# Cross-attention on one core: rows of the output weights requested over three iterations, both parts of x made on GpSimd, the last output parts one place forward

## The chip, the cores and the metric

One core of a Trainium2 chip runs the whole kernel. The metric is the device time of one execution in microseconds (us); the median of three runs before the change is 877.15 us (875.67 to 877.79).

## The reference, cut to what matters

A cross-attention layer with two sets of keys: 120 text tokens and 8 image-prompt tokens, of which a mask made from boxes lets through some. Four batches of 2048 rows, 640 features, 20 heads of 32.

```python
q = split_heads(hidden_states @ w_q, 20)
k, v = split_heads(text @ w_k, 20), split_heads(text @ w_v, 20)
out_text = merge_heads(sdpa(q, k, v))
k_ip, v_ip = split_heads(ip_h @ w_k_ip, 20), split_heads(ip_h @ w_v_ip, 20)
out_ip = merge_heads(sdpa(q, k_ip, v_ip, mask=mask_ip))
out = (out_text + out_ip) @ w_out + b_out
out = out + hidden_states
```

## The kernel before

Everything is fp32. A large product is made of three matmuls on two parts of each operand: the high part is the rounded number, the low part is what the rounding left out. So each of x, the weights, q and the attention result is split into `_hi` (a copy with rounding) and `_lo` (a subtraction).

The 8192 rows are cut into 16 tiles of 512 rows. A **unit** is one tile and one of five groups of four heads, so there are 80 units; unit u belongs to tile u // 5. After a preparation that makes keys, values and mask, every engine walks through the same 83 iterations, written out by hand, and only semaphores keep the engines together. In iteration i the stages stand at different units:

- TensorE: `project(i)` (15 matmuls of 512 columns into `q_bank`), `output(i - 8)` (15 matmuls into the single bank `o_bank`), `value(i - 3)` (32 small matmuls from `by_key`) and `score(i)` (48 small matmuls into `s_bank`). Iterations 0 to 3 make the rest of the values instead of an output. The five output parts of the last tile (`ending`) are made in iterations 81 and 82 and after them.
- VectorE: reads the scores of unit i - 1 (a maximum for each row and head), transposes the two halves of unit i - 2 (`turn`), splits q of unit i between the two halves, reads output i - 8 with bias and residual (`finish`), makes the reciprocals of unit i - 1, splits the output weights (`wo_low`, iterations 6 and 7), and makes the low part of attention unit i - 3 (`att_low`).
- ScalarE: 16 exponentials of unit i - 1 and a small one for the image tokens, the high part of x for a later tile (`split_x`), the high part of the output weights (`split_wo`, iterations 6 and 7: rows 0 to 2, then 3 and 4), the high part of attention unit i - 3 (`att_high`).
- GpSimd: scales the probabilities of unit i - 2 (`scale_probs`: one small and two large multiplications), subtracts the row maximum for the image tokens (`ip_shift`), and makes the low part of x (`x_low`). Of five iterations one has no piece of x, three have one and the fifth has two.
- SyncE: issues every DMA from one queue, in its own order: the eight moves `by_key<-blocks` of unit i - 2, at i = 4 all five rows of the output weights, then x for the split of iteration i + 1, keys and values of the next batch, the store of output i - 8 and the residual two outputs later. `x_raw` has two places.

The scores of unit u may be overwritten only when all exponentials of unit u - 1 are through (`exp_done`), since `s_bank` is there once. An output may be overwritten only when `finish` has read it (`out_done`), since `o_bank` is there once.

Of the kernel before, what the change touches and what calls it, by code (L numbers as in the profile page):

```python
# [47 lines left out]
def attention(nc, ctx, xT, ctxT, boxes, gx, gy, ident, wq, wk, wv, wkip, wvip, wo, bo, outT):  # L48
# [7 lines left out]
    def sem(name):  # L56
        return ctx.enter_context(nc.semaphore(name))
# [93 lines left out]
    kt_hi_done, kt_lo_done, v_mm, v_read, mask_step = (  # L151
        sem("kt_hi_done"), sem("kt_lo_done"), sem("v_mm"), sem("v_read"), sem("mask_step"))

    v_rest_mm, v_rest_read, v_rest_stored, wo_loaded = sem("v_rest_mm"), sem("v_rest_read"), sem("v_rest_stored"), sem("wo_loaded")
    kt_stored, v_stored, first_keys = sem("kt_stored"), sem("v_stored"), sem("first_keys")

    x_loaded = [sem(f"x_loaded{i}") for i in range(2)]
# [45 lines left out]

    def by_row_tile(bank):
        return bank[:, :, 0:W // 2].rearrange("p a (r x) -> p a r x", r=RT)

    def ending_bank(m):
        return s_bank[:, m, :] if m < J else o_bank[:, :]
# [22 lines left out]
    with nc.Block() as block:  # L231

        @block.sync
        def _(sp):
# [48 lines left out]
                sp.wait_ge(v_rest_read, b + 1)  # L283
                sp.dma_start(v_d[0:TEXT, b, HALF:], v_sb[:, b, :]).then_inc(v_rest_stored, 16)

            def load_wo():

                sp.wait_ge(v_rest_read, B)
                for k in range(G):
                    sp.dma_start(wo_raw[:, k, :], wo[k * P:(k + 1) * P, :]).then_inc(wo_loaded, 16)  # L290

            def load_x(c):
                t, k = divmod(c, G)
# [50 lines left out]
            for i in range(LAST):  # L344
                if 0 <= i - 1 < B:
                    keep_rest(i - 1)
                if i == 1:
                    load_values(0)
                if is_unit(i - TURNED):
                    move_blocks(i - TURNED)  # L350
                if i == B:
                    load_wo()
                if i == OUT - 2:

                    sp.wait_ge(v_rest_stored, 16 * B)
                    for p in range(2):
                        load_residual(p)
                for c in split_at(i + 1):
                    load_x(c)
                b, rest = divmod(i, G * TPB)  # L360
                if is_unit(i) and b + 1 < B and rest >= G * (TPB - 1):
                    load_keys(b + 1, rest - G * (TPB - 1))
                if rest == G and b + 1 < B:
                    load_values(b + 1)
                if is_unit(i - OUT):
                    store(i - OUT)
                    if i - OUT + 2 < ENDING:
                        load_residual(i - OUT + 2)
                if i == UNITS + 1:

                    sp.wait_ge(x_lo_done, UNITS)
                    sp.wait_ge(pv_mm, UNITS - 1)
                    for m in range(G):
                        sp.dma_start(ending_residual(m), xT[m * P:(m + 1) * P, -W:]).then_inc(ending_loaded, 16)
# [8 lines left out]
        def _(pe):  # L383
# [166 lines left out]
            for i in range(LAST):  # L550
                if is_unit(i):
                    project(i)
                if i == 0:
                    make_v_ip()
                if i < B:
                    rest_of_values(i)
                if is_unit(i - OUT) and i - OUT < ENDING:
                    output(i - OUT)
                if i == LAST - 2:

                    pe.wait_ge(exp_done, J * UNITS)
                    for k in range(2):
                        for m in range(J):
                            ending(k, m)
                elif i == LAST - 1:
                    for k in range(2, G - 1):
                        pe.wait_ge(att_lo_done, ENDING + k + 1)
                        for m in range(J):
                            ending(k, m)
                    pe.wait_ge(out_done, ENDING)  # L570
                    for k in range(G - 1):
                        ending(k, J)
                if is_unit(i - VALUED):
                    value(i - VALUED)
                if is_unit(i):
                    score(i)
# [5 lines left out]
        def _(act):  # L582
# [60 lines left out]
                nc.scalar.activation(x_hi[:, c, :], raw_place("x", c)[:, 0:W], ACT.Copy).then_inc(x_hi_done, 1)  # L643

            def split_wo(k):
                act.wait_ge(wo_loaded, 16 * G)
                nc.scalar.activation(wo_hi[:, k, :], wo_raw[:, k, :], ACT.Copy).then_inc(wo_hi_done, 1)

            def split_x(c):
                act.wait_ge(x_loaded[c % 2], 16 * ((c - G) // 2 + 1))  # L650
                if c >= XRING:

                    old = c - XRING
                    if old % G < G - 1:
                        act.wait_ge(x_used, (G - 1) * (old // G) + old % G + 1)
                    else:
                        act.wait_ge(q_mm, G * (old // G) + G)
                nc.scalar.activation(x_hi[:, c % XRING, :], x_raw[:, c % 2, :], ACT.Copy).then_inc(x_hi_done, 1)  # L658

            def exps(u, j):  # L660
                act.wait_ge(scores_read, 2 * u + j // 2 + 1)
# [26 lines left out]
            for i in range(LAST):  # L688
                s = i - SCORED
                if is_unit(s):  # L690
                    for j in range(J):
                        exps(s, j)
                    ip_exps(s)
                for c in split_at(i):
                    split_x(c)
                for k in wo_at(i):
                    split_wo(k)
                if is_unit(i - VALUED):
# [3 lines left out]
        def _(dve):  # L702
# [150 lines left out]
            for i in range(LAST):  # L853
# [10 lines left out]
                    turn(r, 1)  # L864
                if i < B:
                    read_rest(i)
                if is_unit(i - OUT):
                    finish(i - OUT)
                if is_unit(s):
                    reciprocals(s)  # L870
                for k in wo_at(i):
# [10 lines left out]
        def _(pool):  # L882
# [17 lines left out]
                                            shares[:, slot, 0, 8 * half:8 * half + 8].unsqueeze(2).to_broadcast([P, 8, TEXT]),  # L900
                                            ALU.mult).then_inc(scaled, 1)

            def x_low(c):
                pool.wait_ge(x_hi_done, c + 1)
                nc.gpsimd.tensor_tensor(x_lo[:, c % XRING, :], x_raw[:, c % 2, :], x_hi[:, c % XRING, :].bitcast(F32),  # L905
                                        ALU.subtract).then_inc(x_lo_done, 1)
# [12 lines left out]
            for i in range(LAST):  # L919
# [2 lines left out]
                if is_unit(i - SCORED):  # L922
                    ip_shift(i - SCORED)
                for c in split_at(i):
                    x_low(c)


# [35 lines left out]
```

## Time and profile before

| | |
|---|---|
| median of three runs | 877.15 us |
| profiled execution, its own time | 874.9 us |
| span in that execution | 872.9 us |
| TensorE matmul busy | 848.0 us (97%) |
| VectorE, ScalarE, GpSimd busy | 713.9, 580.2, 458.1 us |
| mean granted TensorE clock | 0.986 |
| chain that ended last | TensorE 90%, VectorE 4%, ScalarE 2%, DMA 2% |

Busy time of TensorE contains the overlap of pipelined matmuls, so the share of 97% alone says little; the chain of work that ended last says which engine the end waited for. The span falls into a preparation up to about 64 us, an opening up to iteration 8 in which no output is made yet, a steady part, and an ending from iteration 80 on in which no projection is left.

### The profile page before, as it was taken

Reading aid. Unit: us, or ns where it says so; the run is one execution under the profiler, and the core shown is the slowest. Engines: PE = TensorE matmul, PEld = TensorE weight load, DVE = VectorE, ACT = ScalarE, POOL = GpSimd, SP = SyncE. Lnnn points to the kernel's source line nnn. Section 1 sums busy time; section 2 is a strip of 40 time slices with the busy share of each in tenths; the row PEclk is TensorE's granted clock in tenths of the full one; section 3 lists DMA queues with packets and bytes.
Section 4 is the critical chain, followed back from the end, with each engine's and each line's share of the span. In section 5 each row is a group of like instructions: output and inputs, shape, how many; then the busy total and the mean of one; then the engine's idle time right before and its main releaser. Section 6 shows DMA issues by size and latency. Waiting matters only on the chain.

```text
span 872.9 us, 25421 instructions
## 1 busy us (share of the span) xinstructions
PE 848.0 (97%) x9274; PEld 663.7 (76%) x9274; DVE 713.9 (82%) x1137; ACT 580.2 (66%) x2849; POOL 458.1 (52%) x412
## 2 busy tenths in 40 slices
PE   7899888999999999999999999999999999999997
PEld 6798766777777777777777777777777777777775
DVE  4576888888888888888888888888888888888862
ACT  5425766777677767767776777677667767776640
POOL 5303655555664565566555655655565556555530
PEclk9999878999999999999999999999999999999999
DMA  9893794777887878777877887777777778687675
GB/s 317 258 325 93 173 234 111 195 205 185 204 223 184 202 200 211 182 195 188 218 201 193 210 204 204 184 197 195 202 204 185 201 192 206 163 219 170 166 182 181
DMA packets 83667, 173.74 MB, mean 199 GB/s; under 512 B 17272, under 2 KB 25688, under 8 KB 83288
## 3 DMA queue, kind: packets, MB, share of 16 engines
q1 hardware_dynamic: 83544, 172.14, 75.5%
q8 instruction: 73, 1.20, 0.6%
q14 instruction: 50, 0.41, 0.2%
HBM read 62.63 MB, written 24.90 MB: 100 GB/s over the span
## 4 chain that ended last, share of the span: by engine, by line
PE 90%; DVE 4%; ACT 2%; DMA 2%; SPq 1%; issue 1%; DVEq 0%; ACTq 0%
PE s_bank L502 13%; PE q_bank L476 12%; PE q_bank L477 10%; PE q_bank L478 10%; PE o_bank L534 9%; PE o_bank L535 9%; PE o_bank L536 9%; PE pv_bank L518 9%; ACT probs L666 1%; SPq L333 1%; DVE top L801 1%; DVE wq_lo L767 1%; PE s_bank L393 1%; DMA raw<-wkip 1%; DMA by_key<-blocks 1%
## 5 line engine op out<-in xcount | busy, mean ns | idle before, releaser
L666 ACT ACTIVATE probs<-s_bank,top 128x120 f32<-128x120 f32 x1280 | 439.5, 397 | 182.8 <-DVE ip_s L803 182.8
L666 ACT ACTIVATION_READ_ACCUMULATOR probs<-s_bank,top 128x1 f32 x1280 | 311.7, 243 | 0.0
L899 POOL TENSOR_TENSOR probs<-probs,shares 128x960 f32<-128x960 f32 x160 | 285.2, 1805 | 0.0
L905 POOL TENSOR_TENSOR x_lo<-x_raw,x_hi 128x512 fp32r<-128x512 f32 x75 | 95.3, 1280 | 251.3 <-ACT x_hi L658 251.3
L827 DVE STREAM_TRANSPOSE blocks<-probs 128x1024 f32<-128x1024 f32 x160 | 197.7, 1236 | 2.4 <-POOL probs L899 2.2
L801 DVE TENSOR_REDUCE top<-s_bank 128x8 f32<-128x960 f32 x160 | 184.5, 1153 | 10.7 <-PE s_bank L502 2.3
L476 PE MATMUL q_bank<-x_lo,wq_hi 128*128 128x512 f32 x400 | 169.0, 422 | 0.0
L477 PE MATMUL q_bank<-x_hi,wq_lo 128*128 128x512 f32 x400 | 160.4, 401 | 0.0
L478 PE MATMUL q_bank<-x_hi,wq_hi 128*128 128x512 f32 x400 | 160.3, 401 | 0.0
L502 PEld LDWEIGHTS s_bank<-keys,q_hi 32*128 32x128 f32 x2560 | 108.2, 190 | 38.4 <-issue 37.4
L502 PE MATMUL s_bank<-keys,q_hi 32*128 32x128 f32 x2560 | 128.0, 281 | 5.6 <-ACT probs L666 5.1
L849 DVE SCALAR_TENSOR_TENSOR out_sb<-o_bank,bias,residual 128x512 f32<-128x512 f32 x75 | 56.2, 750 | 51.5 <-PE o_bank L536 51.5
L476 PEld LDWEIGHTS q_bank<-x_lo,wq_hi 128*128 128x128 f32 x400 | 76.6, 191 | 21.1
L502 PE MATMUL s_bank<-keys,q_lo 32*128 32x128 f32 x1280 | 91.8, 274 | 0.0
L478 PEld LDWEIGHTS q_bank<-x_hi,wq_hi 128*128 128x128 f32 x400 | 76.4, 191 | 18.7
L477 PEld LDWEIGHTS q_bank<-x_hi,wq_lo 128*128 128x128 f32 x400 | 76.7, 192 | 15.2
L534 PE MATMUL o_bank<-att_even,wo_hi 128*128 128x512 f32 x200 | 78.3, 392 | 0.1
L535 PE MATMUL o_bank<-att_even,wo_lo 128*128 128x512 f32 x200 | 78.3, 391 | 0.0
L536 PE MATMUL o_bank<-att_even,wo_hi 128*128 128x512 f32 x200 | 77.8, 389 | 0.0
L894 POOL TENSOR_TENSOR probs<-ip_e,shares 128x128 f32<-128x128 f32 x80 | 34.0, 426 | 81.6 <-DVE shares L819 81.6
L535 PE MATMUL o_bank<-att_odd,wo_lo 128*128 128x512 f32 x175 | 68.5, 391 | 0.0
L534 PE MATMUL o_bank<-att_odd,wo_hi 128*128 128x512 f32 x175 | 68.2, 390 | 0.0
(118 smaller groups left out, 1240.9 us busy)
## 6 DMA issues: line engine op xcount, KB each, us to landing
by_key<-blocks SPq DMA_DIRECT2D x640, 128.0 KB, 2.5
x_raw<-xT SPq DMA_DIRECT2D x76, 256.0 KB, 3.2
residual<-xT SPq DMA_DIRECT2D x75, 256.0 KB, 3.7
outT<-out_sb SPq DMA_DIRECT2D x75, 256.0 KB, 3.3
raw<-wk SPq DMA_DIRECT2D x8, 320.0 KB, 5.1
raw<-wv SPq DMA_DIRECT2D x8, 320.0 KB, 6.4
raw<-wkip SPq DMA_DIRECT2D x8, 320.0 KB, 3.4
raw<-wvip SPq DMA_DIRECT2D x8, 320.0 KB, 7.7
```

What stands on the lines that cost most here:

```text
L476: nc.tensor.matmul(q_bank[:, :], wq_hi[:, k, cols], x_lo[:, c % XRING, :], start=k == 0, stop=False)
L477: nc.tensor.matmul(q_bank[:, :], wq_lo[:, k, cols], x_hi[:, c % XRING, :], start=False, stop=False)
L478: last = nc.tensor.matmul(q_bank[:, :], wq_hi[:, k, cols], x_hi[:, c % XRING, :], start=False, stop=k == G - 1)
L502: last = nc.tensor.matmul(s_bank[:, j, cols], q[feats, cols], keys[feats, part, g, :], start=n == 0, stop=n == 2)
L534: nc.tensor.matmul(bank[:, :], wo_hi[:, k, cols], att_part(t, 1, k), start=k == 0, stop=False)
L535: nc.tensor.matmul(bank[:, :], wo_lo[:, k, cols], att_part(t, 0, k), start=False, stop=False)
L536: last = nc.tensor.matmul(bank[:, :], wo_hi[:, k, cols], att_part(t, 0, k), start=False, stop=k == G - 1)
L666: last = nc.scalar.activation(probs[:, u % 2, j, rt, 0:TEXT], s_bank[:, j, at:at + TEXT], ACT.Exp, bias=top[:, u % 2, j, rt:rt + 1], accum ...
L801: nc.vector.tensor_reduce(top[:, u % 2, heads, :], bank[:, :, :, 0:TEXT], AX_X, ALU.max, negate=True)
L827: nc.vector.transpose(blocks[:, slot, :, :, at, :].rearrange("p l h i q -> p i (l h) q"), probs[:, slot, 2 * half:2 * half + 2, :, :].rear ...
L899: nc.gpsimd.tensor_tensor(part, part, shares[:, slot, 0, 8 * half:8 * half + 8].unsqueeze(2).to_broadcast([P, 8, TEXT]), ALU.mult).then_in ...
L905: nc.gpsimd.tensor_tensor(x_lo[:, c % XRING, :], x_raw[:, c % 2, :], x_hi[:, c % XRING, :].bitcast(F32), ALU.subtract).then_inc(x_lo_done, 1)
```

## The change

Three edits. The five rows of the output weights get a semaphore each and are requested in iterations 4 (rows 0 and 1), 5 (rows 2 and 3) and 6 (row 4), each behind the moves of that iteration and ahead of its x; ScalarE waits for the one row that it splits. The high part of x is no longer made by ScalarE but by GpSimd, ahead of the subtraction that was there already; GpSimd now waits for the load of x, for the place in the ring, and for its own copy. Outputs 72 and 73 are both made in iteration 80, output 74 in iteration 81 and none in iteration 82, on all three engines that have to do with them.

```diff
+    def outputs_at(i):
+        p = i - OUT
+        if not is_unit(p) or p >= ENDING:
+            return ()
+        return {UNITS: (p, p + 1), UNITS + 1: (p + 1,), UNITS + 2: ()}.get(i, (p,))
...
-            def load_wo():
+            def load_wo(k):
                 sp.wait_ge(v_rest_read, B)
-                for k in range(G):
-                    sp.dma_start(wo_raw[:, k, :], wo[k * P:(k + 1) * P, :]).then_inc(wo_loaded, 16)
+                sp.dma_start(wo_raw[:, k, :], wo[k * P:(k + 1) * P, :]).then_inc(wo_loaded[k], 16)
...
-                if i == B:
-                    load_wo()
+                for k in {B: (0, 1), B + 1: (2, 3), B + 2: (4,)}.get(i, ()):
+                    load_wo(k)
...
-                if is_unit(i - OUT):
-                    store(i - OUT)
-                    if i - OUT + 2 < ENDING:
-                        load_residual(i - OUT + 2)
+                for p in outputs_at(i):
+                    store(p)
+                    if p + 2 < ENDING:
+                        load_residual(p + 2)
...
-                if is_unit(i - OUT) and i - OUT < ENDING:
-                    output(i - OUT)
+                for p in outputs_at(i):
+                    output(p)
...
             def split_wo(k):
-                act.wait_ge(wo_loaded, 16 * G)
+                act.wait_ge(wo_loaded[k], 16)
...
-                for c in split_at(i):
-                    split_x(c)
                 for k in wo_at(i):
                     split_wo(k)
...
-                if is_unit(i - OUT):
-                    finish(i - OUT)
+                for p in outputs_at(i):
+                    finish(p)
                 if is_unit(s):
                     reciprocals(s)
...
-            def x_low(c):
+            def split_x(c):
+                pool.wait_ge(x_loaded[c % 2], 16 * ((c - G) // 2 + 1))
+                if c >= XRING:
+                    old = c - XRING
+                    if old % G < G - 1:
+                        pool.wait_ge(x_used, (G - 1) * (old // G) + old % G + 1)
+                    else:
+                        pool.wait_ge(q_mm, G * (old // G) + G)
+                nc.gpsimd.tensor_copy(x_hi[:, c % XRING, :], x_raw[:, c % 2, :]).then_inc(x_hi_done, 1)
                 pool.wait_ge(x_hi_done, c + 1)
                 nc.gpsimd.tensor_tensor(x_lo[:, c % XRING, :], x_raw[:, c % 2, :], x_hi[:, c % XRING, :].bitcast(F32),
                                         ALU.subtract).then_inc(x_lo_done, 1)
...
                 if is_unit(i - SCORED):
                     ip_shift(i - SCORED)
                 for c in split_at(i):
-                    x_low(c)
+                    split_x(c)
```

## Rows read from the trace of the kernel before

**Rows 1.** The page: busy time, share of the span and instructions of TensorE.
```profile
PE 848.0 (97%) x9274; PEld 663.7 (76%) x9274; DVE 713.9 (82%) x1137; ACT 580.2 (66%) x2849; POOL 458.1 (52%) x412
```
**Rows 2.** Chain that ended last, whole span: start us, us, what.
```profile
149.80 1.49 PE s_bank L502 x46
...
833.98 1.52 PE s_bank L502 x47
...
863.32 1.11 PE pv_bank L518 x32
```
**Rows 3.** The same chain in the opening, 93 to 150 us.
```profile
120.15 3.34 DMA x_raw<-xT
...
139.96 0.43 PE q_bank L477
...
144.89 0.23 PE q_bank L477
```
**Rows 4.** Timeline of TensorE in the opening: start us, us, instruction, [idle before <-releaser].
```profile
100.98 1.10 PE L518 MATMUL pv_bank<-by_key,values_even 64*32 64x256 f32 x32 [0.85 <-DMA by_key<-blocks]
103.55 0.47 PE L502 MATMUL s_bank<-keys,q_hi 32*128 32x128 f32 x4 [1.47 <-ACT probs L666]
...
126.77 0.80 PE L476 MATMUL q_bank<-x_lo,wq_hi 128*128 128x512 f32 x1
...
137.01 0.33 PE L502 MATMUL s_bank<-keys,q_hi 32*128 32x128 f32 x4 [3.59 <-ACT probs L666]
```
**Rows 5.** Timeline of VectorE in the opening.
```profile
124.80 4.65 DVE L790 TENSOR_TENSOR wo_lo<-wo_raw,wo_hi 128x640 fp32r<-128x640 f32 x3 [1.47 <-ACT wo_hi L647]
...
129.98 1.14 DVE L801 TENSOR_REDUCE top<-s_bank 128x8 f32<-128x960 f32 x1
...
138.25 2.33 DVE L790 TENSOR_TENSOR wo_lo<-wo_raw,wo_hi 128x640 fp32r<-128x640 f32 x2 [0.47 <-ACT wo_hi L647]
...
141.10 1.14 DVE L801 TENSOR_REDUCE top<-s_bank 128x8 f32<-128x960 f32 x1
```
**Rows 6.** Timeline of SyncE's queue in the opening.
```profile
108.81 2.50 SPq L290 DMA_DIRECT2D wo_raw<-wo  x5
...
122.72 5.11 SPq L333 DMA_DIRECT2D by_key<-blocks  x8
```
**Rows 7.** Groups by line and form: count, busy us, mean ns, idle before.
```profile
L899 POOL TENSOR_TENSOR probs<-probs,shares 128x960 f32<-128x960 f32 x160 | 285.2, 1805 | 0.0
...
L905 POOL TENSOR_TENSOR x_lo<-x_raw,x_hi 128x512 fp32r<-128x512 f32 x75 | 95.3, 1280 | 251.3 <-ACT x_hi L658 251.3
...
L894 POOL TENSOR_TENSOR probs<-ip_e,shares 128x128 f32<-128x128 f32 x80 | 34.0, 426 | 81.6 <-DVE shares L819 81.6
...
L745 DVE TENSOR_TENSOR wv_lo<-raw,wv_hi 128x640 fp32r<-128x640 f32 x4 | 3.3, 826 | 0.1
```
**Rows 8.** Timelines of one steady iteration with two pieces of x.
```profile
544.51 2.52 POOL L905 TENSOR_TENSOR x_lo<-x_raw,x_hi 128x512 fp32r<-128x512 f32 x2 [4.12 <-ACT x_hi L658]
...
543.72 1.23 ACT L658 ACTIVATE x_hi<-x_raw 128x512 fp32r<-128x512 f32 x2
...
539.53 1.24 DVE L827 STREAM_TRANSPOSE blocks<-probs 128x1024 f32<-128x1024 f32 x1
```
**Rows 9.** Timelines of TensorE, VectorE and SyncE's queue in the ending.
```profile
838.72 0.39 PE L536 MATMUL o_bank<-att_even,wo_hi 128*128 128x512 f32 x1
...
840.14 1.10 PE L518 MATMUL pv_bank<-by_key,values_odd 64*32 64x256 f32 x32 [1.03 <-DMA by_key<-blocks]
...
841.39 0.47 PE L534 MATMUL o_bank<-att_even,wo_hi 128*128 128x512 f32 x1
...
840.53 0.71 DVE L849 SCALAR_TENSOR_TENSOR out_sb<-o_bank,bias,residual 128x512 f32<-128x512 f32 x1
842.66 0.29 DVE L815 TENSOR_REDUCE sums<-ip_e 128x16 f32<-128x128 f32 x1 [1.42 <-ACT ip_e L676]
...
848.63 4.97 SPq L333 DMA_DIRECT2D by_key<-blocks  x8
```

More of the change, by code:

```diff
@@ L152, in attention @@
         sem("kt_hi_done"), sem("kt_lo_done"), sem("v_mm"), sem("v_read"), sem("mask_step"))
-    v_rest_mm, v_rest_read, v_rest_stored, wo_loaded = sem("v_rest_mm"), sem("v_rest_read"), sem("v_rest_stored"), sem("wo_loaded")
+    v_rest_mm, v_rest_read, v_rest_stored, wo_loaded = sem("v_rest_mm"), sem("v_rest_read"), sem("v_rest_stored"), [sem(f"wo_loaded{k}") for k in range(G)]
     kt_stored, v_stored, first_keys = sem("kt_stored"), sem("v_stored"), sem("first_keys")
@@ L645, in split_wo @@
             def split_wo(k):
-                act.wait_ge(wo_loaded, 16 * G)
+                act.wait_ge(wo_loaded[k], 16)
                 nc.scalar.activation(wo_hi[:, k, :], wo_raw[:, k, :], ACT.Copy).then_inc(wo_hi_done, 1)
[L649 to L658, printed above, removed]
             def exps(u, j):
```

## The prediction

> **What bounds the kernel now.** The page first: TensorE is busy for 97% of the span [rows 1]. Its matmuls overlap in the record, so I went on to the chain that ended last, in order of time. From unit 8 to unit 79 the scores stand on it as a clock: the first starts at 149.80 and the last at 833.98 [rows 2], 71 steps of 9.636 us. In this stretch TensorE waits for nobody, and an edit that takes work from other engines is worth nothing there unless it makes one of them late. What can be won or lost lies before 149.80 and after 833.98, so I read the timelines of single engines there. In the opening look at the idle times of TensorE in brackets: 0.85 and 1.47 us near 102, and 3.59 us before the scores of unit 7 [rows 4]. Behind such gaps the half clock stands: matmuls of 512 columns follow each other at 0.43 us instead of 0.23 [rows 3], that is 1.2 instead of 2.4 GHz. In the ending there is one wait of 1.03 us for a DMA, and a short one behind it [rows 9].
>
> **Opening: the weight rows and x.** Before, the chain runs through x: its DMA is issued at 120.15 and lands after 3.34 us [rows 3], ScalarE waits for it before it splits the weights, and VectorE, free at 124.80 - 1.47 = 123.33, starts the three `wo_lo` at 124.80 and is through after 4.65 us; then comes `att_low`, and the scores of unit 6 are read from 129.98 [rows 5]. They had been ready at 126.77, where TensorE goes on to the next projection [rows 4]: 3.2 us lost. From that reading to the next scores, at 137.01, it is 7.03 us, of which the exponentials take most.
>
> After, ScalarE has no x to wait for, and rows 0 and 1 have been there for long. VectorE can start at 123.35. Row 2 now stands where x stood in the queue; a row is a quarter larger than a piece of x, so I put its landing at 123.7 and its high part at 124.5. The three subtractions cost 1.55 each in [rows 5]; a like one, `wv_lo`, cost 0.826 [rows 7]. GpSimd then waits for x, as it waited before, so I take 0.83: the third ends at 125.8, `att_low` (0.6) at 126.4, and the reading starts when the scores are there, 126.85. With 1.55 each it starts at 128.6. The Trainium skill (GPSIMD Engine Reference, section 8) says that GpSimd shares its SBUF interfaces with VectorE and that the two collide in VectorE instructions with two SBUF inputs; the two prices of this same subtraction fit that. The scores of unit 7 then start at 126.85 + 7.03 = 133.9.
>
> Queued behind row 2 on ScalarE is `att_high`, then the exponentials of unit 6, so each us that the row lands after about 124 comes back in full. On SyncE rows 2 and 3 cost two issues of 0.5 [rows 6] ahead of x, the values and the eight moves of unit 4: these end near 128.8 instead of 127.8 and land some 2 to 3 us later, before the product that needs them ended in the old run (137.01 - 3.59 = 133.4, 1.1 of it work). x itself lands near 125.3; GpSimd's split, the small scaling and a half (0.43 + 1.8 [rows 7]) are through before 130.1, and VectorE asks for that half at about 129.6, ahead of a q that is ready at 132.2. Covered by 1.4 us; beyond that it shifts unit 7.
>
> The gap before unit 7 shrinks from 3.59 to 0.5 us, so I expect no half clock behind it, which before cost 12 matmuls x 0.20 plus 0.7 in the scores = 3.1 us. TensorE alone would then reach the scores of unit 8 at 133.9 + 1.5 + 3.5 + 3.5 + 1.2 = 143.6. But VectorE is the later: its second pair of `wo_lo` can start at 135.4 (exponentials end at 133.8, second half of `turn` 1.2, reciprocal 0.6) instead of 138.25, the reading of unit 7 follows 2.85 later as before (141.10 - 138.25 [rows 5]) at 138.25, and unit 8 follows 7.03 behind that, at 145.3; with 1.55 per subtraction at 146.1. Against 149.80 the gain is 3.7 to 4.5; I take 3.9. If row 2 is late and all five subtractions cost 1.55, it is 1.4.
>
> **Steady part: GpSimd makes both parts.** It removes 75 copies from ScalarE, which is worth nothing: ScalarE is not late there. On GpSimd the subtraction costs 1.28, and 251.3 us of waiting for the high part stand before it [rows 7]. The copy itself is not in the trace. The bounds are 0.43, an operation with a quarter of the columns, and 1.28, the same shape with one more input; I take 0.85, halfway. GpSimd's next work is the scaling, behind it VectorE's `turn`, behind that the split of q. The tightest iteration has two pieces of x: ScalarE took them at 543.72 without waiting [rows 8], so they had landed. From there 2 x (0.85 + 0.1 + 1.28) ends at 548.2, against 547.03 before; the first half is scaled at 550.4, `turn` wants it at 539.53 + 9.64 = 549.2, so `turn` and q are 1.3 late: q is split at 553.0. The scores that need it start at 149.80 + 42 x 9.636 = 554.5. So 1.5 us are left, 0.6 with a copy of 1.28. Cost zero; the cover is gone at a copy of about 1.6.
>
> **Ending: two outputs in iteration 80.** The bank is there once, so output 73 must wait for `finish` of output 72, which VectorE ends at 840.53 + 0.71 = 841.24, behind its reading and both transposes [rows 9]. Output 73 started at 841.39 before and cannot start earlier now. What was done in that wait, the product of unit 77 (1.02 us and its gap), now comes behind output 73. So everything up to the last product at 863.32 [rows 2] moves by 1.1 us. No work is saved anywhere: all of it still stands ahead of that product, and its tail is the same. On VectorE the second `finish` stands ahead of the reciprocal of unit 79: it ends near 845.8, so the reciprocal, at 842.66 before, is 3.1 later, and the last moves are issued at 851.7 instead of 848.63 and take 4.97 [rows 9]. With about 2.5 to land that is 859.2, 5 us ahead of 864.4: covered. SyncE's earlier store waits for the same `finish`, ahead of these moves, and is free.
>
> The gap costs more than its length if the clock falls. TensorE stands from 839.11 (838.72 + 0.39) to 841.39, 2.3 us in one piece. The gap of 1.03 us and a short one behind it left the clock whole; 0.85 and 1.47, the same 2.3 in sum, with a product between them, were followed by half clock [rows 4], and so was 3.59. I take the nearer row: it falls. Price 3.1 us, as after unit 7; all behind it is TensorE's own work, so nothing hides it.
>
> **Sum.** -3.9 + 0 + 1.1 + 3.1 = +0.3 us. Against the profiled execution that is 874.9 + 0.3 = 875.2; that execution is 2.25 us below the median of the runs, against which I predict: 877.15 + 0.3 = 877.45.
>
> **Rivals.**
> *The clock holds in the ending.* For it: the work right before and after the gap is dense, and a gap of 1.03 did no harm. Against it: the 2.3 us above. The sum is -2.8: 874.35. The Trainium skill (TensorE: Matmul & The Clock Gate, Part 1) says that the watch on activity does not restart with the kernel, so that the point of change varies from run to run; no run here shows it, but by that runs of both kinds could stand side by side.
> *The rows land late.* SyncE issues row 2 only at 120.15, behind eight moves, and ScalarE and VectorE then wait on that row where before all five had landed; gain 1.4, ending as forecast: +2.8, 879.95. For it: one queue carries everything. Against it: x in the same place took 3.34.
> *GpSimd becomes late: slower.* The place is the iteration with two pieces of x, of which there are 15; it decides at a copy of 1.6 us. At 1.9 each pair ends 0.6 later than is covered: 15 x 0.6 = 9 us, near +9: 886.5. For it: GpSimd's time per element is long, 1.28 us for 512, and the Trainium skill (GPSIMD Engine Reference, section 4.1) counts it as about half as fast as VectorE with two inputs. The same section calls one input roughly line rate, which speaks against it, as does the smaller number of operands.
> *The change does nothing in the opening*, because another wait stands right behind: then +4.2, inside the second rival's chance.
>
> **How the numbers follow.** A measurement of this kernel can tell about 0.3%, 2.6 us, from no change. Forecast 0.48, its own range 875.9 to 879.0 from the 1.5 us that the opening's bounds leave; clock holds 0.34; rows late 0.11; GpSimd late 0.07. Faster by over 0.3%: 0.20 of the second case, whose middle lies just there, and 0.05 of the first: 0.25. Slower: 0.05 of the first, 0.07 of the third, 0.07 of the last: 0.19. The rest, 0.56, is the same. The range leaves out GpSimd late and the tails: 873.2 to 880.2.
>
> **What would show it.** Opening: the reading of unit 6 right behind its scores near 126.9, the wait before unit 7 under 1 us, full clock from about 131 on, and the scores of unit 8 near 146. If `wo_hi` waits for a DMA beyond 124.5 in iteration 6, the third case holds. Steady: steps of 9.64 as before, no wait of the scores for `q_lo`, a copy under 1.3 us. Ending: the product of unit 77 behind output 73, a gap of some 2.3 us before it, and a clock of 0.5 behind that gap or not, which separates the first two cases. The forecast is wrong if steps in the steady part change at all, or if the last product does not come later in relation to the scores of unit 79.

## The result, and the profile after

Beside runs of the kernel before (19 of each), the changed kernel took 874.12 us against 876.29 in the median. The ratio of the runs is 0.9966, with a 95% interval of 0.9951 to 0.9981. So it is faster by 0.34%, 2 to 3 us (the two medians alone differ by 2.17 us), where +0.3 us was forecast. A second comparison (the last pair of experiments below) gave 0.9959 (0.9942 to 0.9976).

The page of the changed kernel, against [rows 1] and [rows 7]: busy times of the engines, the granted TensorE clock in 40 slices, and the two groups that make x.

```profile
PE 844.8 (97%) x9274; PEld 661.0 (76%) x9274; DVE 711.0 (82%) x1137; ACT 542.2 (62%) x2774; POOL 505.3 (58%) x487
...
PEclk9999988999999999999999999999999999999999
...
L905 POOL CAST x_hi<-x_raw 128x512 fp32r<-128x512 f32 x75 | 46.1, 615 | 151.2 <-DMA x_raw<-xT 151.2
...
L907 POOL TENSOR_TENSOR x_lo<-x_raw,x_hi 128x512 fp32r<-128x512 f32 x75 | 97.5, 1299 | 6.0
```

75 copies have gone from ScalarE (580.2 to 542.2 us busy) to GpSimd (458.1 to 505.3). The copy takes 0.615 us there, half of the subtraction's 1.299, and what GpSimd waits for is now the DMA of x itself. The granted clock is under 0.9 in two slices only, both in the opening.

The timeline of TensorE in the opening, against [rows 4]: start us, us, instruction, [idle before <-releaser].

```profile
101.16 1.10 PE L524 MATMUL pv_bank<-by_key,values_even 64*32 64x256 f32 x32 [1.56 <-DMA by_key<-blocks]
103.03 0.33 PE L508 MATMUL s_bank<-keys,q_hi 32*128 32x128 f32 x4 [0.77 <-ACT probs L661]
...
111.70 0.35 PE L508 MATMUL s_bank<-keys,q_hi 32*128 32x128 f32 x4 [0.65 <-ACT probs L661]
...
120.92 1.10 PE L524 MATMUL pv_bank<-by_key,values_even 64*32 64x256 f32 x32 [0.85 <-DMA by_key<-blocks]
...
132.08 1.77 PE L524 MATMUL pv_bank<-by_key,values_even 64*32 64x256 f32 x32 [4.88 <-DMA by_key<-blocks]
```

The gap of 3.59 us before the scores of unit 7 is gone, but in the same place stands one of 4.88, and it waits for something else: not for the exponentials, but for the eight moves of unit 4. The chain that ended last, in the opening, against [rows 3], says so too (start us, us, what):

```profile
127.05 4.98 DMA by_key<-blocks
132.08 1.77 PE pv_bank L524 x32
133.85 2.76 PE s_bank L508 x42
...
139.04 0.36 PE q_bank L484
139.40 0.23 PE q_bank L482
...
145.95 1.49 PE s_bank L508 x47
```

In this execution the piece of x has left the chain, and the moves have taken its place. Behind their gap the half clock holds (0.43 us from matmul to matmul) until 139.4. The timelines of VectorE and of SyncE's queue, against [rows 5] and [rows 6], with GpSimd in one steady iteration with two pieces of x, against [rows 8], and TensorE and VectorE in the ending, against [rows 9]:

```profile
123.14 2.66 DVE L783 TENSOR_TENSOR wo_lo<-wo_raw,wo_hi 128x640 fp32r<-128x640 f32 x3
...
126.33 1.14 DVE L794 TENSOR_REDUCE top<-s_bank 128x8 f32<-128x960 f32 x1
...
134.08 1.97 DVE L783 TENSOR_TENSOR wo_lo<-wo_raw,wo_hi 128x640 fp32r<-128x640 f32 x2
...
136.66 1.16 DVE L794 TENSOR_REDUCE top<-s_bank 128x8 f32<-128x960 f32 x1
...
118.72 1.15 SPq L296 DMA_DIRECT2D wo_raw<-wo  x2
119.92 0.43 SPq L302 DMA_DIRECT2D x_raw<-xT  x1
...
122.70 4.95 SPq L339 DMA_DIRECT2D by_key<-blocks  x8
...
539.61 0.61 POOL L905 CAST x_hi<-x_raw 128x512 fp32r<-128x512 f32 x1 [2.94 <-DMA x_raw<-xT]
...
542.22 1.28 POOL L907 TENSOR_TENSOR x_lo<-x_raw,x_hi 128x512 fp32r<-128x512 f32 x1
...
837.87 0.47 PE L540 MATMUL o_bank<-att_even,wo_hi 128*128 128x512 f32 x1 [2.28 <-DVE out_sb L842]
...
839.24 0.63 PE L542 MATMUL o_bank<-att_even,wo_hi 128*128 128x512 f32 x1
839.66 0.63 PE L540 MATMUL o_bank<-att_even,wo_hi 128*128 128x512 f32 x1
...
843.07 1.09 PE L524 MATMUL pv_bank<-by_key,values_odd 64*32 64x256 f32 x32
...
837.01 0.71 DVE L842 SCALAR_TENSOR_TENSOR out_sb<-o_bank,bias,residual 128x512 f32<-128x512 f32 x1
```

VectorE no longer waits before the three `wo_lo`, and they take 2.66 us instead of 4.65. GpSimd is through with two pieces of x in 3.9 us (542.22 + 1.28 - 539.61). In the ending the gap of 2.3 us is there, behind the `finish` of output 72, and the product of unit 77 follows only behind output 73.

For what follows, each profile is cut at four places that the timeline of TensorE shows: the preparation up to the scores of unit 2, the **opening** from there to the scores of unit 8, the **steady part** to the scores of unit 79, and the **ending** to the last product. Three executions of the kernel before and four of the changed one, the first of each from the profiles above, the others from unchanged copies (e13 to e16, e18 below):

```
us            preparation   opening   steady part   ending
before           85.16       64.57      684.18       29.34
before, e13      85.72       63.54      685.36       29.31
before, e15      85.14       62.91      684.07       30.21
mean             85.34       63.67      684.54       29.62
after            84.63       61.25      684.51       32.22
after, e14       84.31       58.54      685.18       32.19
after, e16       84.17       61.30      684.29       30.55
after, e18       84.92       57.56      685.07       32.22
mean             84.51       59.66      684.76       31.80
difference       -0.83       -4.01       +0.22       +2.18   sum -2.44
forecast          0          -3.9         0          +4.2    sum +0.3
```

### The profile page after: what moved, and what is told of

It is laid out like the page before. It is cut to its first block, busy times and chain, and to the rows that moved or that the text cites. A ratio compares the mean times of both kernels' runs of the same rounds, so it can differ in the third digit from the quotient of the medians.

```text
span 872.3 us, 25421 instructions
## 1 busy us (share of the span) xinstructions
PE 844.8 (97%) x9274; PEld 661.0 (76%) x9274; DVE 711.0 (82%) x1137; ACT 542.2 (62%) x2774; POOL 505.3 (58%) x487
## 4 chain that ended last, share of the span: by engine, by line
PE 88%; DVE 3%; SPq 3%; DMA 3%; ACT 2%; issue 1%; POOL 1%; DVEq 0%; POOLq 0%; ACTq 0%
PE s_bank L508 13%; PE q_bank L482 11%; PE q_bank L483 10%; PE q_bank L484 10%; PE o_bank L541 9%; PE o_bank L540 9%; PE o_bank L542 9%; PE pv_bank L524 9%; SPq L339 2%; ACT probs L661 1%; DMA by_key<-blocks 1%; DVE top L794 1%; DVE blocks L820 1%; DVE wq_lo L760 1%; DMA raw<-wkip 1%
## 5 line engine op out<-in xcount | busy, mean ns | idle before, releaser
L905 POOL CAST x_hi<-x_raw 128x512 fp32r<-128x512 f32 x75 | 46.1, 615 | 151.2 <-DMA x_raw<-xT 151.2
L907 POOL TENSOR_TENSOR x_lo<-x_raw,x_hi 128x512 fp32r<-128x512 f32 x75 | 97.5, 1299 | 6.0
```

## The experiments

All medians stand beside the kernel before on the same chip. e1 to e4 ran on one chip, e5 to e8 on a second, e9 to e12 on a third, e13 to e16 on a fourth, e17 and e18 together on the second again.

**The parts alone.** e1 undoes the outputs one place forward; e2, e3 and e4 make one part alone: the outputs, GpSimd's split, the rows over three iterations.

```diff
 e1, against the changed kernel; e2 has the line that goes here, and outputs_at for store, output and finish, in the kernel before
-        return {UNITS: (p, p + 1), UNITS + 1: (p + 1,), UNITS + 2: ()}.get(i, (p,))
+        return (p,)
 e3, against the kernel before: split_x goes from act to pool, ahead of x_low; the rows stay in iteration 4
+                nc.gpsimd.tensor_copy(x_hi[:, c % XRING, :], x_raw[:, c % 2, :]).then_inc(x_hi_done, 1)
 e4, against the kernel before
-                if i == B:
-                    load_wo()
+                for k in {B: (0, 1), B + 1: (2, 3), B + 2: (4,)}.get(i, ()):
+                    load_wo(k)
```

> The changed kernel with the outputs of the last iterations put back (72, 73, 74 in iterations 80, 81, 82). First theory, the opening is worth more against the median than against the one profiled execution: the ending costs 1.1 + 3.1 = 4.2 us as forecast, so the opening alone gives 2.2 + 4.2 = 6.4 us, a time near 869.9 where the kernel before has 876.3. Second theory, the clock falls in the ending only in part of the executions: the opening gives the 3.9 us of the forecast, a time near 872.4.

> The kernel before with nothing but the outputs moved forward. First theory: slower by 1.1 + 3.1 = 4.2 us, and the profile shows half clock behind a gap of 2.3 us in the ending. Second theory: slower by 1.1 us in the executions in which the clock holds and by 4.2 us in the others, some 1.7 us in the median.

> The kernel before with nothing but GpSimd making both parts of x; all five rows are still sent for in iteration 4. If the weights were late because ScalarE stood waiting for x ahead of them, this alone brings the whole gain of the opening, 3.9 us or more, and the steady steps stay at 9.64 us. If the rows in one go are what delays the opening, it brings under 1 us.

> The kernel before with nothing but the rows sent for over three iterations. If ScalarE's wait for x is what counts, rows 2 and 3 ahead of x in the queue make x land 1.8 us later and the kernel slower by about 2 us. If the rows in one go were what delays the opening, it is faster by 3 us or more.

```
                                us       ratio   95% interval       opening   ending
e1 rows + GpSimd              874.16    0.9971   0.9950 to 0.9991    59.82     29.92
e2 outputs alone              877.78    1.0017   0.9994 to 1.0040    63.06     32.18
e3 GpSimd alone (6 runs)      870.47    0.9934   0.9909 to 0.9959    60.81     29.32
e4 rows alone                 878.25    1.0023   1.0002 to 1.0044    66.12     29.32
```

e1 met neither of its expectations (869.9 and 872.4): with the outputs put back it is no faster than the changed kernel (0.9971 against 0.9966). e2 came out near its second theory, some 1.5 us slower by the ratio, and its interval leaves out the 4.2 us of the first. e3 (5.8 us faster by the ratio) and e4 (2 us slower) came out as the first of their two expectations.

GpSimd's split is what wins: with it the opening is at most 61.3 us with no further edit of loads or matmuls, without it at least 62.9. The rows alone lose, and the timelines of e4 (VectorE, ScalarE, TensorE) show how:

```profile
127.22 4.67 DVE L789 TENSOR_TENSOR wo_lo<-wo_raw,wo_hi 128x640 fp32r<-128x640 f32 x3 [3.74 <-ACT wo_hi L646]
...
126.46 1.97 ACT L646 ACTIVATE wo_hi<-wo_raw 128x640 fp32r<-128x640 f32 x3
...
139.45 0.48 PE L501 MATMUL s_bank<-keys,q_hi 32*128 32x128 f32 x4 [3.60 <-ACT probs L665]
```

ScalarE still waits for x ahead of the weights, x is now queued behind the rows, and `wo_lo` starts 2.4 us later than in [rows 5]. With GpSimd's split in place that wait has gone, and the rows cost nothing that the openings show: 57.6 to 61.3 us with them (mean of six profiles 59.8), 60.0 to 60.8 with the rows in iteration 4 (mean of four 60.4).

**Is it the clock that limits the opening?** e5 is e3 with nine matmuls of no use in each of iterations 4 to 7, which leave TensorE's gaps shorter.

```diff
+                if B <= i < OUT:
+                    pe.wait_ge(v_rest_read, B)
+                    fill(o_bank[:, :], 7)
...
+                if B <= i < OUT:
+                    fill(o_bank[:, :], 2)
```

> GpSimd making both parts of x, the rest as before, and in iterations 4 to 7 nine matmuls more on constant operands whose result nobody reads (seven ahead of the product, two behind it), so that TensorE does not stand. If the half clock in the opening is what the single executions differ by, it is gone, the scores of unit 8 follow those of unit 4 after some 37 us instead of 42.4, the time is 4 to 5 us below that of the kernel without the filling (870.5), and the executions lie closer together. If the opening is limited by the saturated DMA queue, the products wait for their DMAs all the same and the gain is under 1.5 us.

872.45 us, 0.9951 (0.9931 to 0.9972): no better than e3. Two views of e5, TensorE's timeline and then its busy time, granted clock and DMA share in two stretches (us, busy, clock, share, GB/s):

```profile
124.56 1.66 PE L518 MATMUL pv_bank<-by_key,values_even 64*32 64x256 f32 x32 [4.42 <-DMA by_key<-blocks]
```
```profile
110.00:120.00 10.00, 9.33 (x108) 1.00 0.96 249
120.00:130.00 10.00, 5.58 (x83) 0.75 1.06 235
```

Up to 120 us TensorE is nearly full and at full clock, and then it waits 4.42 us for the moves of unit 3 all the same, as e3 does for 4.08 us: a full clock ahead of the wait doesn't shorten it. The clock falls behind the wait, so the expectation that it would be gone isn't met. From there to the scores of unit 8 TensorE has no further wait, and the idle matmuls themselves stand in its way, partly at half clock. So the opening of 63.39 us is no clean measure of what the clock costs.

**The transfers.** e7 is e1 with two loads of 256 KB that nobody needs behind rows 2 and 3. e10 and e11 ask for the next batch's values five iterations later, on e3 and on e1.

```diff
 e7
+                if k in (2, 3):
+                    sp.wait_ge(v_rest_stored, 16 * B)
+                    sp.dma_start(out_sb[:, k - 2, :], xT[k * P:(k + 1) * P, 0:W]).then_inc(extra_loaded, 16)
 e10, e11
-                if rest == G and b + 1 < B:
+                if rest == 2 * G and b + 1 < B:
```

> Rows over three iterations and both parts of x on GpSimd, without the moved outputs, and behind rows 2 and 3 in the queue another 512 KB of loads that nobody needs. If the bytes ahead of the moves of unit 4 are what the three iterations cost, the moves land 512 KB / 225 GB/s = 2.3 us later still and the kernel is 1.5 to 2.3 us slower than without these loads (ratio 0.997 to the kernel before, so about 0.9995). If the order of the queue costs nothing, it is the same within 0.5 us.

> Both parts of x on GpSimd, rows and outputs as before, and the values of the next batch (640 KB) requested five iterations later, out of the stretch in which the DMA engines are busy without a break. If the queue is what the opening now waits for, the moves land 640 KB / 225 GB/s = 2.8 us earlier and the kernel is 1.5 to 3 us faster than without this (ratio near 0.991). If the exponentials are the bound, it is the same within 0.5 us.

> Rows over three iterations and both parts of x on GpSimd, outputs as before, and the values of the next batch five iterations later. If the rows cost time because they stand in a full queue ahead of the moves, the room made here pays for it: 2 us or more faster than with the values in their old place (ratio 0.997), near 0.990. If the cost comes from ScalarE's wait for row 2, it stays at 0.996 to 0.997.

e7: 876.40 us, 0.9997 (0.9976 to 1.0017), by the medians 2.2 us more than e1, close to the expectation, though the two intervals overlap. The opening grows from 59.82 to 63.99, behind the wait for the moves of unit 4 in TensorE's timeline. The chain that ended last (second line) has these moves land 7.23 us after their last issue; in the changed kernel it is 4.98, 4.52 (e16) and 5.14 (e18):

```profile
136.89 1.96 PE L528 MATMUL pv_bank<-by_key,values_even 64*32 64x256 f32 x32 [4.90 <-DMA by_key<-blocks]
...
129.61 7.23 DMA by_key<-blocks
```

So bytes put ahead of the moves make them land later, by 2.1 to 2.7 us in these profiles; that the time grows as much is likely, not shown. But e10 (876.03, 0.9983, 0.9961 to 1.0005) and e11 (874.04, 0.9973, 0.9951 to 0.9995) missed the gain: taking the values' bytes out gained nothing, and in e10 the steady part is 2 us longer (686.54).

TensorE's timelines say why little could be gained. For the moves of unit 4 it waits in all six profiles with GpSimd's split and the rows over three iterations (0.32 to 4.88 us), but in none of the four with the rows in iteration 4, so e10 had nothing to gain there; nor in the one profile of e11, where the values no longer stand ahead of these moves. What is left is a wait one product earlier, for the moves of unit 3 (4.98 us in e10, 3.73 in e11). These are issued ahead of the place from which the values were taken, and the kernel before waits for them too (3.39 us). What delays them stays open.

**GpSimd's cover.** e8 is e3 with the copy made three times, each waiting for the one before.

```diff
+                for n in range(2):
+                    nc.gpsimd.tensor_copy(x_hi[:, c % XRING, :], x_raw[:, c % 2, :]).then_inc(copied, 1)
+                    pool.wait_ge(copied, 2 * (c - G) + n + 1)
                 nc.gpsimd.tensor_copy(x_hi[:, c % XRING, :], x_raw[:, c % 2, :]).then_inc(x_hi_done, 1)
```

> GpSimd making both parts of x, the rest as before, with the copy made three times, so that each piece takes about 1.4 us more on GpSimd. By the forecast the cover in the iteration with two pieces ends at a copy of 1.6 us; with 2.05 the pair ends 2.4 later than with 0.85, 0.9 beyond the cover, 14 tiles: some 12 us slower than with one copy (870.5). If GpSimd has more room than that, it is the same.

881.68 us, 1.0053 (1.0030 to 1.0077), against 0.9934 and 0.9957 for one copy: 8 to 10 us more. In its profiled execution (878.85 us, one of its shorter ones) the steady part is 690.58 us, against 684.0 to 685.4 in the other profiles but e10. Where e8's TensorE waited between 150 and 830 us (waited for: us in total, times, longest):

```profile
PE q_bank L477 <- POOL x_lo L905: 2.4, 3, 1.3
PE pv_bank L519 <- DMA by_key<-blocks: 2.3, 2, 1.4
```

The same view of the changed kernel has one wait of 0.5 us. The three copies take some 2.0 us (546.12 to 548.09 in one iteration), which is too long; the 0.615 is inside the cover, and where between the two it ends isn't shown. The way it costs isn't the expected one: TensorE waits for `x_lo` itself, and only three times, not once in each of 14 tiles.

**The ending.** e6 is the changed kernel with nine matmuls of no use in the gap before output 73. e9 makes GpSimd's split and the outputs, with the rows in iteration 4; e12 is e9 with the product of unit 77 put back between outputs 72 and 73.

```diff
 e6
+                    if p == ENDING - 2:
+                        fill(q_bank[:, :], 9)
 e12
+                    if p == ENDING - 2:
+                        value(i - VALUED)
```

> The changed kernel with nine matmuls more on constant operands, whose result nobody reads, between outputs 72 and 73, where TensorE stood for 2.3 us. If the clock falls behind that gap in most executions, at 1.8 us as in the two profiles with the moved outputs, this is 1.5 to 1.8 us faster than the changed kernel (874.1) and the ending from the scores of unit 79 to the last product shrinks from 32.2 to 30.4 us. If it falls seldom, the median does not move.

> Both parts of x on GpSimd and the outputs moved forward, rows as before, against the same without the moved outputs (ratio 0.993). If the two terms read in the profiles (1.1 us for the product that no longer fills the gap, 1.8 us for half clock behind it) hold in every execution, the ratio is 0.9967, 2.9 us more. If the clock falls seldom, it is near 0.9946, 1.1 us more.

> As the kernel with both parts of x on GpSimd and the outputs moved, but the product of unit 77 made between outputs 72 and 73, where TensorE otherwise stands. Both terms of the ending should go: the ending from the scores of unit 79 to the last product back from 32.2 to 29.4 us, the ratio back to that of the kernel without the moved outputs, 0.993. If moving the outputs costs something else, on VectorE or in the queue, 1 us or more stays.

```
              us       ratio   95% interval       opening   ending
e6          872.58    0.9957   0.9936 to 0.9978    60.21     30.54
e9          874.68    0.9984   0.9967 to 1.0001    60.48     32.14
e12         872.38    0.9952   0.9933 to 0.9971    59.97     32.77
```

With the gap filled there is no half clock, and the ending is 30.54 us, 1.2 above the 29.3 of most profiles without the outputs moved: that is the order alone. That the filling makes the whole faster isn't shown: e6's 0.9957 stands against 0.9966 and 0.9959 for the changed kernel. e9, at 0.9984, lies above both of its expectations (0.9967 and 0.9946). e12's median is 2.3 us below e9's on the same chip, as the order would have it, though in its one profile TensorE waited 1.89 us for the moves of unit 77 and the clock fell, so that profile shows nothing of it.

**Where the rest lies.** The steps of the first two profiles came out near the forecast, while the medians lay 2 us lower. Unchanged copies of both kernels were profiled again.

> The kernel before, unchanged, for a second profiled execution cut into the same stages as the first (scores of unit 2 to unit 8, to unit 79, to the last product): 64.6, 684.2 and 29.3 us there. The medians moved by some 2 us more than the two profiles differ. If the first profile of before simply fell on a short execution, this one shows a longer stage: an opening of 65.5 to 67.5 us, with the ending at 29.3. If instead the loss in the ending is smaller in an average execution than in the profile of the changed kernel, before's stages stand as they were (64.0 to 65.2 us in the opening), and it is the changed kernel's ending that varies.

> The changed kernel, unchanged, for a second profiled execution: 61.25, 684.5 and 32.2 us in the first. If before's profile was the odd one: opening 60 to 62, ending 32.2 with its half clock again. If the loss in the ending is smaller on average: an ending of 30.4 (the 1.1 us of order alone, full clock held) in this one or in the other look.

> The kernel before, unchanged, third profiled execution: as for the second. Before's profile an odd one: opening 65.5 to 67.5 us; the ending's price smaller on average: opening 64.0 to 65.2 us.

> The changed kernel, unchanged, third profiled execution: as for the second. Before's profile an odd one: opening 60 to 62 us, ending 32.2 us; the ending's price smaller on average: ending 30.4 us.

875.74 and 874.83 us for before, 871.68 and 871.76 for after; their stages stand in the table above. The longer opening of before isn't there: 63.54 and 62.91, shorter than in the first profile. The ending does vary. TensorE in the ending of e14, then of e16:

```profile
835.51 0.47 PE L540 MATMUL o_bank<-att_even,wo_hi 128*128 128x512 f32 x1 [2.28 <-DVE out_sb L842]
...
836.53 0.63 PE L540 MATMUL o_bank<-att_even,wo_hi 128*128 128x512 f32 x1
836.96 0.63 PE L541 MATMUL o_bank<-att_even,wo_lo 128*128 128x512 f32 x1
...
840.72 1.09 PE L524 MATMUL pv_bank<-by_key,values_odd 64*32 64x256 f32 x32
```
```profile
837.24 0.47 PE L540 MATMUL o_bank<-att_even,wo_hi 128*128 128x512 f32 x1 [2.28 <-DVE out_sb L842]
...
838.24 0.39 PE L541 MATMUL o_bank<-att_even,wo_lo 128*128 128x512 f32 x1
838.46 0.39 PE L542 MATMUL o_bank<-att_even,wo_hi 128*128 128x512 f32 x1
...
840.82 1.09 PE L524 MATMUL pv_bank<-by_key,values_odd 64*32 64x256 f32 x32
```

The same program, the same gap of 2.28 us, the same chip: in one the matmuls follow at 0.43 us and the 15 of output 73 take 5.21 us, in the other at 0.23 and they take 3.58. The half clock here costs 1.63 us, and it doesn't always come. Shorter gaps can bring it too: in four profiles without the outputs moved TensorE waits 1.65 to 2.11 us for the moves of unit 77 (e1, e7, e11, e15), and behind one of these waits, 1.95 us in e11, the clock fell; e11's ending is 31.65 us, where the others have 29.8 to 30.2.

**Does the ending's cost show in the medians?** GpSimd's split alone beside the whole change, on one chip, with no edit to either.

> Both parts of x on GpSimd and nothing else, beside the whole change on the same chip. If the three edits add up as the stages of the profiles say (rows over three iterations 0 on top of this one, the outputs one place forward +2.0 to +2.9 us in the ending), this version is 2 to 3 us below the whole change, at a ratio of 0.993 to 0.995 to the kernel before, with an ending of 29.3 us. If the outputs one place forward cost nothing on average, the two are within 1 us.

> The whole change, unchanged, beside the version above: 0.9966 of the kernel before by the result so far, 2 to 3 us above the version above if the ending's cost stands, with an ending of 32.2 us where its half clock shows and 30.5 us where it does not.

e17: 873.20 us, 0.9957 (0.9938 to 0.9977), opening 60.17, ending 29.33. e18: 873.47 us, 0.9959 (0.9942 to 0.9976), opening 57.56, ending 32.22. The expected 2 to 3 us between them aren't there: e18's profile loses 2.9 in the ending and wins 2.6 in the opening. Whether the rows over three iterations really win in the opening once GpSimd makes x is not settled: e1 lay 3.7 us above e3 on the first chip, but e3's low ratio of 0.9934 came from six runs, and the same program gave 0.9957 as e17. No version was measured that is clearly below the changed kernel.

## Why the prediction was wrong

**Failed: the price of the half clock in the ending** ("Price 3.1 us, as after unit 7", and "I take the nearer row: it falls"). The 3.1 came from another gap: 12 matmuls at 0.20 and 0.7 in the scores. In the ending eight matmuls ran at the half clock in e14 (836.11 to 839.47), and the price by the same gap with and without is 1.63. And it was taken as certain: of six profiles that hold this gap unfilled (after, e2, e9, e14, e16, e18) five show it and e16 doesn't. So the step, put at +4.2, is +2.9 with the half clock, +1.2 without it, and +2.18 on the mean of the table, whose base includes e15, where before lost 0.9 us itself, waiting 2.11 us for moves ahead of the product of unit 77. That is 2.0 of the 2.7 us between forecast sum and measured sum. The ratios can't size the step as closely: +1.5 (e2 against before), -0.4 (changed kernel against e1), +0.2 (e18 against e17), +2.4 (e9 against e17; +4.4 against the six runs of e3).

The rival "clock holds in the ending" gave 874.35, near the 874.12, but that is in part luck: e14 and the first profile show the half clock, e16 doesn't, so executions of both kinds stand side by side. The second half of the argument in the rivals had said so, by the Trainium skill (TensorE: Matmul & The Clock Gate, Part 1): the watch on activity isn't restarted with the kernel, so the point of change varies from run to run. The traces agree: the first matmul at half clock starts 0.60 us after the end of the gap in e14 and 1.37 in the first profile, and in e16 there is none. That this is the reason, no run tests. The forecast had the rule at hand and still chose one outcome.

**Not forecast: 0.8 us less in the preparation.** Up to the scores of unit 0 neither of the two kernels differs in what bounds it, and from there to unit 2 each takes 17.38 us (85.16 - 67.78 before, 84.63 - 67.25 after). All 20 profiles reach unit 2 between 83.9 and 86.9 us, and the two ends are nearly those of one program: 83.93 in e3, 86.83 in e17. So 0.8 us is well within the scatter of single executions.

**Opening: right in size, in part for another reason.** -3.9 was forecast, -4.0 measured on the means; single openings of the changed kernel lie between 57.56 and 61.30, so the agreement to 0.1 is luck. Right, in the first profile: x leaves the chain, VectorE starts its subtractions at 123.14 (forecast 123.35), three cost 2.66 (0.89 each; forecast 0.83), and the reading of unit 6 starts at 126.33 (126.85). But it starts then because VectorE is through with its work, not because the scores are: those were ready at 123.44.

Wrong: the moves of unit 4 were to land ahead of the product that needs them; that was worked out against the time at which the old run used them (133.4 - 1.1 = 132.3). They land at 132.03, not far from the forecast's 130.8 to 131.8, but TensorE, earlier by then, is ready for them at 132.08 - 4.88 = 127.20. So the wait before unit 7 isn't under 1 us in the sense that the forecast meant, and the full clock doesn't hold from 131 on but returns at 139.4. The scores of unit 7 start at 133.78 (133.9) behind these moves; by the path of the forecast it would have been 126.33 + 7.03 = 133.36, so, as an estimate from these times, TensorE would have stood here for some 5 us even with the moves in time. VectorE, which was to set unit 8, reads unit 7 at 136.66, 1.6 us before its forecast time, and TensorE itself, at half clock, sets unit 8, at 145.88. That this lies within the forecast's 145.3 to 146.1 is luck.

The forecast also passed over a wait of the kernel before, 3.39 us for the moves of unit 3 (first line below). Where the long wait stands, and with it the half clock, parts the four openings of the changed kernel. In the first profile and in e16 it is the wait for unit 4 (4.88 and 4.80 us). The half clock then falls between 130 and 140 us, where it delays unit 8, and the openings are 61.3 us. In e14 and e18 it is the wait for unit 3 (2.92 and 3.46 us). The half clock falls between 120 and 130 us, from 130 on the clock is full, as forecast, and the openings are 58.5 and 57.6 us. The kernel before, then e18: two waits, and two stretches of 10 us (columns as for e5; the clock is 0.66, then 1.00):

```profile
122.11 1.96 PE L518 MATMUL pv_bank<-by_key,values_even 64*32 64x256 f32 x32 [3.39 <-DMA by_key<-blocks]
```
```profile
120.71 1.10 PE L524 MATMUL pv_bank<-by_key,values_even 64*32 64x256 f32 x32 [3.46 <-DMA by_key<-blocks]
...
131.83 1.10 PE L524 MATMUL pv_bank<-by_key,values_even 64*32 64x256 f32 x32 [1.73 <-DMA by_key<-blocks]
...
120.00:130.00 10.00, 9.29 (x95) 0.66 1.02 258
130.00:140.00 10.00, 8.27 (x105) 1.00 0.86 221
```

The moves of unit 4 come no sooner in e18 than in e16: the product that waits for them starts 46.9 and 47.0 us behind the scores of unit 2. So the 3.7 us between these two openings go with the place of the half clock and not with those moves. What decides the place was not tested.

The three `wo_lo` also bear on the rule that was weighed (the Trainium skill, GPSIMD Engine Reference, section 8): before, 4.65 us for three beside GpSimd's subtraction and scaling (1.38, 1.02 and 2.40 each); after, 2.66, of which the two that start before GpSimd has its x at 124.51 take 0.76 and 0.81 and the third, beside it, 1.25. The trace agrees.

**Steady part: right.** 0 forecast, +0.2 on the means, within their scatter. The copy was put at 0.85 and takes 0.615, inside the bounds of 0.43 and 1.28; e8 shows the rival's price, 8 to 10 us for a copy of some 2.0 where +9 was worked out for 1.9, but not its path: that was 0.6 us for each of 15 pairs by way of `turn` and q, and the trace has three waits for `x_lo`.

**Rows late:** the third case is not seen in the changed kernel (VectorE's first `wo_lo` doesn't wait), but e4 shows it where ScalarE keeps x.

**The chances:** faster by over 0.3% had 0.25, and 0.34% came. With 1.1 + 1.6 in the ending the sum would have been -1.2, and with one execution in six at full clock about -1.5 us: still inside "no change", with a larger chance for faster.

## What to carry to other kernels

Price a fall of the clock by the matmuls that will stand in it (count times 0.20 us here) rather than by another gap, and give it a chance instead of a yes or no. Ask too whether another engine is the later one where it falls: where it fell one unit later in the opening, the openings were some 3 us longer. When a wait is taken off the chain, look for the next transfer in the same queue with a margin of its own: its cover counts from when the new run will ask for it, not from when the old one did. Cut several profiled executions of the same kernel into stages before a difference of 2 us is put down to a step: openings of one program differed by 3.7 us.

## What was not expected of the hardware

The one-input copy of 512 columns on GpSimd took 0.615 us against 1.299 for the subtraction with two inputs. It fits the Trainium skill (GPSIMD Engine Reference, section 4.1), which counts one input as roughly line rate and two as about half as fast as VectorE. The trace agrees: VectorE's own copy and subtraction of this shape (`q_hi`, `q_lo`) take 0.65 and 0.69 us. The forecast went halfway. A gap of 2.28 us was followed by the half clock in one execution of a program and not in another. And with TensorE kept busy by idle matmuls (e5) at full clock up to 120 us, the wait for the moves stayed: around 120 to 130 us the DMA engines are full (share 1.06 in e5, 1.03 in the changed kernel), and the moves of unit 4 land 4.98 us after their last issue, where the median of all moves is 2.5. The DMA issues of the changed kernel (KB each, median us to landing) and, behind them, TensorE in three stretches of its opening (columns as for e5):

```profile
by_key<-blocks SPq DMA_DIRECT2D x640, 128.0 KB, 2.5
```

```profile
110.00:120.00 10.00, 9.35 (x95) 0.66 0.63 159
120.00:130.00 10.00, 6.35 (x96) 1.00 1.03 260
130.00:140.00 10.00, 7.92 (x90) 0.66 0.83 213
```
